# Layer 0's neighbour sums with the counts as the stationary operand, turned by DMA

## The chip, the cores and the metric

One core of one Trainium2 chip runs the whole kernel. The metric is device microseconds for one execution, the median of several runs.

## The reference, cut to what matters

A graph network on 1250 nodes of 512 features and 40000 edges: a layer norm, then four experts of two layers each. In each layer a node takes the mean of its neighbours' rows times one matrix, plus a bias, plus its own row times another matrix, then a ReLU. Each node keeps its two best experts by a gate.

```python
def sage_conv(h, W_l, b_l, W_r):
    aggr = segment_sum(h[src], dst, num_segments=n) * inv_deg
    return aggr @ W_l + b_l + h @ W_r
h = maximum(layernorm(x), 0.0)               # input of all experts
for e in range(4):
    h_e = relu(sage_conv(h,   Wl[e, 0], bl[e, 0], Wr[e, 0]))   # layer 0
    h_e = relu(sage_conv(h_e, Wl[e, 1], bl[e, 1], Wr[e, 1]))   # layer 1
out = x + sum over the node's top 2 experts of gate * h_e
```

## The kernel before, in words

The edges become a matrix of counts, `C3[source in tile, source tile, target]` (10 tiles of 128 nodes, the last of 98), built by one-hot matmuls. The neighbour sum is then a matmul with the counts. Every float operand is split into a high and a low f16 part, so a product takes three matmuls (`PAIRS`) and a sum over counts two.

The stages, in order:

- **Counting** (line 1389 on): PE makes 64 groups of counts and between them the own-row products of layer 0, `h @ Wr` for 4 experts x 10 tiles (`r_half`, line 1375). DVE moves each of the 40 results out as `Rout` (`r_out`, line 960) and SP stores it to `R_dram` (line 350).
- **Degrees** (lines 1415 to 1424): three pieces of 417 targets, ones as the stationary operand, 10 matmuls a piece. DVE makes the inverses `inv_bc`, spread over all partitions (lines 1130 to 1137).
- **Layer 0's neighbour sums** (lines 1466 to 1496): 12 pieces (4 feature blocks x 3 target pieces of 417 columns). The features `y` are stationary, the counts move; 20 matmuls a piece into a ring of 4 PSUM banks. The result stands already with features on the partitions. DVE scales it by `inv_bc` (line 1231), ACT writes the high half to `aT` (line 725), DVE the low half (line 1221). Between the pieces PE turns the counts, 10 blocks of 128x128 a piece (`ct_half`, line 1457), ACT copies them to `cts`, and SP stores them to `CT_dram` (line 377), from which layer 1 gathers. PE also turns the inverse degrees into a column (`inverse_columns`, line 1426) and makes the ranks (`ranks`, line 1433). On DVE, `gates_before_exp` (line 1139) stands after the second piece and `slots` (line 1174) after the fifth.
- **Layer 0's products** (line 1511 on): 40 tiles, k = 10 e + t, of 12 matmuls into a ring of 6 banks. DVE adds the own-row sum (line 1266), which SP has loaded back from `R_dram` into `h1` (`load_r`, line 355); ACT takes the ReLU as the high half (line 745), DVE the low half (`l0_low`, line 1252), SP stores the tile to `H_dram` (`store_h`, line 389). In the same loop the weights of layer 1 are prepared expert by expert: a load by POOL (`load_b`, `load_pair`), the largest value (`w1_max` on DVE, `bounds_T` on PE, `w1_row` on DVE, `spread_bound` on PE, `w1_scales` on DVE), then `w1_high` on ACT and `w1_low` on DVE in two halves. Each step has its place at a fixed k. `load_b(1)` goes into the same tile `W32b` as expert 0's weights and so waits for `w1_low(0)`.
- **Layer 1** (line 1541 on): 23 slots of 128 chosen (node, expert) pairs. For each: a gather of the node's counts (POOL), their turn by DMA (SP, `turn_counts`), `aggregate` on PE, the halves `ahl` (ACT, DVE), their turn by DMA (`turn_aggregate`), a gather of own rows from `H_dram` and their turn (`turn_own`), two products and the weighted addition to the output.

SP's queue and POOL's queue are each worked off in the order of the code: a wait in front holds back all transfers behind it.

Of the kernel before, what the change touches and what calls it, by code (L numbers as in the profile page):

```python
# [14 lines left out]
P = 128  # L15
# [11 lines left out]
def sage_moe_kernel(nc, x, src, dst, gate_W, gate_b, Wl, bl, Wr, out):  # L27
# [28 lines left out]
    NC = [(0, 417), (417, 417), (834, 416)]  # L56
    NCW = 417
# [6 lines left out]
    L0 = FC * len(NC)  # L64
# [5 lines left out]
    assert L0 % SLOTS == 0 and NT % 2 == 0  # L70

    with ExitStack() as ctx:
# [23 lines left out]
        cts = at("cts", 40960, [P, 3, NPAD], F16)  # L96
# [9 lines left out]
        aT = at("aT", 147456, [P, 2, FC, N], F16)  # L106
        csel_first = at("csel_first", 139264, [P, NT, P], F16)
# [25 lines left out]
        inv_bc = at("inv_bc", 200256, [P, N], F32)  # L133
# [97 lines left out]
        def W0(e):  # L231
# [10 lines left out]
        LG, IC, WT, WB = 64, 256, 384, 320  # L242
# [12 lines left out]
                 "slow_counted slow_read slow_evac C_ready deg_ps inv_ready invcol_ps ring_full agg0_scaled "  # L255
                 "agg0_hi agg0_lo w0max w0all w0scale wr_hi wr_lo r_full r_evac hotB_ready edge_cols "
                 "mean_ready dev_ready absB_ready ct_ps ct_evac ct_stored wl_hi wl_lo w1max w1max_T w1row w1all w1scale "
# [7 lines left out]
        R_RUNS = [(e, t, t + HALF) for e in range(3) for t in (0, HALF)] + [(3, 0, 2), (3, 2, HALF), (3, HALF, NT)]  # L265
        r_in = [sem(f"r_in{k}") for k in range(len(R_RUNS))]
        ct_out = [sem(f"ct_out{k}") for k in range(3)]
# [20 lines left out]

        def rows_of(e, t):
            return e * N + t * P, ROWS[t]  # L290
# [3 lines left out]
        def columns_of(i):  # L294
            return csel_first if i == 0 else csel[i % 2]
# [11 lines left out]
        def bound_row(e):  # L307

            return ps_a[1][0:1, WT:WT + P] if e == 0 else ps_z[0][0:1, 0:P]

        def bound_column(e):
            return ps_a[1][:, WB:WB + 1] if e == 0 else ps_z[1][:, 0:1] if e < E - 1 else ps_z[0][:, P:P + 1]
# [12 lines left out]
        def _(sp):  # L325
# [21 lines left out]
            for r in range(KT):  # L347
# [3 lines left out]
                if r == 2:  # L351

                    sp.dma_start(out, x).then_inc(S["out_init"], 16)
# [10 lines left out]
            sp.wait_ge(S["flag_ready"], 1)  # L364
            need_slow = sp.value_load(flag_i[:], min_val=0, max_val=1)
            for k in range(3):
                sp.wait_ge(r_stored[k], 16 * ((KT - 1 - k) // 3 + 1))
            sp.wait_ge(S["C_ready"], 1)
            sp.wait_ge(S["logits_ps"], 1)
            with sp.If(need_slow == 0):  # L370
                for i in range(4):
                    load_r(i)
            load_r(5)
            load_r(6)
            for j in range(NT):
                sp.wait_ge(S["ct_evac"], 2 * (j + 1))
                sp.dma_start(CT_dram[j * P:j * P + ROWS[j], :], cts[0:ROWS[j], j % 3, :]).then_inc(ct_out[j % 3], 16)
            with sp.If(need_slow != 0):
                for j in range(NT):
                    sp.wait_ge(S["rest_evac"], 3 * (j + 1))  # L380
                    sp.dma_start(CTr_dram[j * P:j * P + ROWS[j], :], cts[0:ROWS[j], j % 3, :]
                                 ).then_inc(rest_out[j % 3], 16)
                for k in range(3):
                    sp.wait_ge(rest_out[k], 16 * ((NT - 1 - k) // 3 + 1))
                sp.wait_ge(S["ring_full"], L0)
                for i in range(4):
                    load_r(i)
# [7 lines left out]
            for q in range(3):  # L395
                sp.wait_ge(ct_out[q], 16 * ((NT - 1 - q) // 3 + 1))
            load_r(4)
            def turn_counts(i):

                sp.wait_ge(ctg_in[i % 2], 16 * (i // 2 + 1))  # L400
                if i >= 3:
# [21 lines left out]
            for k in range(KT):  # L423
                store_h(k)
                if k == 24:
                    turn_counts(0)
                if k == 3 * NT:
# [5 lines left out]
                if k == 16:  # L433
                    sp.wait_ge(S["w1_lo"], 2)
                    load_r(7)
                    load_r(8)

            turn_counts(1)
            turn_counts(2)
# [1205 lines left out]
```

## Time and profile before

| | us |
|---|---|
| median of 3 runs | 618.71 (614.99 to 620.44) |
| the profiled execution, its own time | 623.08 |
| its span | 621.3 |
| counting ends, degrees begin | 208.8 |
| layer 0's products begin | 271.3 |
| layer 0's products end | 381.9 |
| steady slots of layer 1 begin | 405.9 |

A row of the timeline gives start, length, engine, line, operation and count, and in brackets how long the engine stood idle before it and what ended that. The chain of waits runs back from the last instruction and names at each step what released it. A line of the DMA issues ends with the median time from issue to landing.

### The profile page before, as it was taken

The page shows a single profiled execution, that of the slowest core. Times are in us where ns is not written, and L with a number is a line of the kernel's source. Part 1 is how long each engine was busy: PE and PEld are TensorE (multiplying, and loading weights), DVE is VectorE, ACT ScalarE, POOL GpSimd, SP SyncE. Part 2 cuts the span into 40 slices and gives each one's busy share as a digit, 9 for nine tenths or more (in the row PEclk, how much of TensorE's full clock was granted, in tenths as well). Part 3 has the DMA queues.
Part 4 walks back from the last instruction along what each step waited for, and adds up shares of the span by engine and source line. Part 5 has one row for each costly group of instructions (what it writes and reads, how often), then busy time and mean ns, then how long its engine had stood idle before and what let it go on. Part 6 is the DMA issues. An engine that isn't in the chain of part 4 may idle for free.

```text
span 621.3 us, 9453 instructions
## 1 busy us (share of the span) xinstructions
PE 559.9 (90%) x2891; PEld 276.8 (45%) x2891; DVE 359.8 (58%) x893; ACT 263.5 (42%) x527; POOL 129.5 (21%) x129
## 2 busy tenths in 40 slices
PE   2369879899999899999989997999999999999991
PEld 2244445545544446654434443444444444444440
DVE  7787998999999595937869777123111111011110
ACT  4749897989997033525342421031111111111110
POOL 2010000001000000771020010343443433433311
PEclk9999998979999898999979999999999999999997
DMA  8836543415111595266575485889999999998951
GB/s 256 259 106 238 190 161 102 171 64 187 64 69 52 181 353 169 82 198 191 207 273 177 159 282 180 147 172 175 182 192 172 171 193 174 170 195 166 172 79 18
DMA packets 120253, 104.83 MB, mean 169 GB/s; under 512 B 89760, under 2 KB 89760, under 8 KB 120128
## 3 DMA queue, kind: packets, MB, share of 16 engines
q1 hardware_dynamic: 107120, 64.26, 41.9%
q0 software_dynamic: 13072, 39.75, 23.8%
q8 instruction: 39, 0.64, 0.4%
q14 instruction: 22, 0.18, 0.1%
HBM read 52.42 MB, written 32.45 MB: 137 GB/s over the span
## 4 chain that ended last, share of the span: by engine, by line
PE 66%; DVE 15%; DMA 5%; issue 5%; ACT 3%; DVEq 2%; SPq 1%; POOL 0%; POOLq 0%; ACTq 0%
PE ps_a L1580 18%; PE ring L1572 14%; PE ps_z L1375 7%; PE ring L1533 5%; PE ring L1356 5%; PE ring L1479 5%; PE ps_a L1375 4%; PE ps_a L1533 4%; DVE hotA L1060 3%; DMA W32b<-in_L_gnn_Wr_dram 2%; DVEq L1071 2%; DVE inv_bc L1133 1%; DMA xs<-in_x_dram 1%; DVE C L1074 1%; DMA CT_dram<-cts 1%
## 5 line engine op out<-in xcount | busy, mean ns | idle before, releaser
L1299 DVE SCALAR_TENSOR_TENSOR ahl<-ring,tab,ahl 128x512 f16<-128x512 f32 x23 | 17.3, 751 | 148.4 <-ACT ahl L770 148.4
L679 ACT ACTIVATE zt<-iota,nslo_c 125x128 f16<-125x128 f16 x288 | 90.3, 386 | 9.6 <-PE ring L1356 4.8
L1572 PE MATMUL ring<-h,csel 128*128 (+1 forms) x396 | 89.1, 379 | 0.0
L1375 PE MATMUL ps_z<-Wr,hT 128*128 128x512 f16 (+1 forms) x312 | 76.8, 387 | 5.2 <-DVE Rout L968 5.2
L1060 DVE TENSOR_SCALAR hotA<-iota,col_c 125x160 f16<-125x160 f16 (+3 forms) x320 | 72.9, 293 | 0.5 <-issue 0.5
L770 ACT ACTIVATE ahl<-ring,tab 128x512 f16<-128x512 f32 x23 | 15.8, 687 | 119.6 <-PE ring L1572 115.3
L1580 PE MATMUL ps_a<-W,agT 128*128 x276 | 63.3, 379 | 0.9 <-DMA agT<-ahl 0.9
L1580 PE MATMUL ps_a<-W,hsel 128*128 x276 | 63.2, 379 | 0.0
L580 POOL DMA_INDIRECT out_dram<-tb,tab x23 | 38.1, 1658 | 119.4 <-ACT tb L756 105.0
L1572 PEld LDWEIGHTS ring<-h,csel 128*128 128x128 f16 (+1 forms) x396 | 38.8, 98 | 46.7
L1533 PE MATMUL ring<-W0ab,aT 128*128 128x512 f16 (+1 forms) x264 | 58.1, 379 | 0.0
L1356 PE MATMUL ring<-hotA,hotB 125*128 125x160 f16 (+3 forms) x320 | 54.5, 301 | 3.2 <-DVE hotB L1063 3.2
L682 ACT ACTIVATE hotB<-zt,ones 125x640 f16<-125x640 f16 x64 | 49.6, 775 | 2.1
L1375 PEld LDWEIGHTS ps_z<-Wr,hT 128*128 128x128 f16 (+1 forms) x312 | 31.1, 101 | 37.5 <-DVE Rout L968 6.1
L1479 PE MATMUL ring<-C,y 128*128 128x417 f16 (+1 forms) x240 | 46.1, 348 | 1.0 <-DVE inv_bc L1134 0.9
L756 ACT ACTIVATE tb<-tb,tab 128x512 f32<-128x512 f32 x23 | 16.6, 722 | 70.5 <-DVE tb L1292 70.5
L1375 PE MATMUL ps_a<-Wr,hT 128*128 128x512 f16 (+1 forms) x168 | 43.1, 399 | 3.2 <-DVE Wr L950 1.9
L1356 PEld LDWEIGHTS ring<-hotA,hotB 125*128 125x128 f16 x320 | 30.2, 99 | 27.5 <-DVE hotB L1063 3.7
L1580 PEld LDWEIGHTS ps_a<-W,agT 128*128 128x128 f16 x276 | 26.7, 97 | 33.9 <-issue 1.3
L1580 PEld LDWEIGHTS ps_a<-W,hsel 128*128 128x128 f16 x276 | 27.0, 98 | 32.6
L1533 PEld LDWEIGHTS ring<-W0ab,aT 128*128 128x128 f16 (+1 forms) x264 | 26.7, 101 | 29.9
L1292 DVE SCALAR_TENSOR_TENSOR tb<-ps_a,sc,b1all 128x512 f32<-128x512 f32 x23 | 17.2, 750 | 35.9 <-PE ps_a L1580 35.9
(251 smaller groups left out, 688.3 us busy)
## 6 DMA issues: line engine op xcount, KB each, us to landing
W<-in_L_gnn_Wl_dram POOLq DMA_DIRECT2D x10, 1024.0 KB, 6.4
R_dram<-Rout SPq DMA_DIRECT2D x36, 256.0 KB
H_dram<-h SPq DMA_DIRECT2D x36, 256.0 KB
W<-in_L_gnn_Wr_dram POOLq DMA_DIRECT2D x6, 1024.0 KB, 9.2
h<-R_dram SPq DMA_DIRECT2D x4, 1024.0 KB
h<-R_dram SPq DMA_DIRECT2D x3, 1280.0 KB, 11.5
C<-C SPq DMA_DIRECT2D x1, 2925.0 KB, 12.6
CT_dram<-cts SPq DMA_DIRECT2D x9, 320.0 KB, 2.5
```

Source lines behind the costliest of these rows:

```text
L580: nc.gpsimd.indirect_dma_start(out=out, out_offset=bass.IndirectOffsetOnAxis(ap=tab[:, i, 2:3], axis=0), in_=tb[:, i % 2, :], in_offset=No ...
L679: nc.scalar.activation(absB[:, g % 2, c, :], iota16[0:EP, 0:P], ACT.Abs, bias=nslo_c[:, c, g:g + 1]).then_inc(S["absB_ready"], 1)
L682: nc.scalar.activation(hotB[:, u, 0:n, :], absB[:, g % 2, 0:n, :], ACT.Relu, scale=-1.0, bias=ones32[0:EP, :]).then_inc(S["hotB_ready"], 1)
L1060: ins = V.tensor_scalar(hotA[:, u, c, 0:width], iota16[0:EP, 0:width], cols[:, c, gi], None, ALU.is_equal)
L1292: V.scalar_tensor_tensor(out=tb[:, i % 2, :], in0=ps_a[i % 2][:], scalar=sc[:, ALPHA, bass.ds(e_i, 1)], in1=b1all[:, bass.ds(e_i, 1), :].r ...
L1299: V.scalar_tensor_tensor(out=ahl[:, 1, :], in0=ring[i % 2][:], scalar=inv_of[:, i:i + 1], in1=ahl[:, 0, :], op0=ALU.mult, op1=ALU.subtract ...
L1356: mm = T.matmul(ring[u][:, 0:width], hotB[:, u, c, :], hotA[:, u, c, 0:width], start=(start and c == 0), stop=(stop and c == CH - 1))
L1375: mm = T.matmul(ps_r[r % 3][0:ROWS[t], :], hT[:, b, f, t * P:t * P + ROWS[t]], Wr16[:, e % 2, a, f, :], start=(f == 0 and n == 0), stop=(f ...
L1479: return T.matmul(ring[i % SLOTS][:, 0:w], y[0:r, k, t, c * P:(c + 1) * P], M3[0:r, t, n0:n0 + w], start=start, stop=stop)
L1533: mm = T.matmul(l0_ring[k % L0_SLOTS][0:r, :], aT[:, b, f, t * P:t * P + r], W0(e)[:, a, f, :], start=(f == 0 and n == 0), stop=(f == FC - ...
L1572: mm = T.matmul(total[:], columns[0:ROWS[s], s, :], hrow(s, b), start=False, stop=(s == NT - 1 and b == 1))
L1580: mm = T.matmul(ps_a[i % 2][:], left[:, b, f, :], W1[:, bass.ds(e_i, 1), a, m, f, :].rearrange("p o d -> p (o d)"), start=(first and f == ...
```

## The change

What it does:

- **Own-row products.** Those of experts 0 and 1 are written by `r_out` where `load_r` put them before (`own_sum`, in `h1`), with no store and no load. Those of experts 2 and 3 go by `R_dram` as before, 20 stores and 3 + 2 loads.
- **Degrees.** 100 matmuls of one column, counts stationary, give the degrees on the partitions; DVE takes the inverse on 10 columns. `inverse_columns` goes. `gates_before_exp` now stands ahead of the inverses.
- **Neighbour sums.** 10 tiles of 128 targets, counts stationary, 512 features moving, 20 matmuls a tile. ACT and DVE write the two halves, scaled, to `al` (6 buffers), and SP turns each tile by a DMA transpose to `aT[t]`. The counts are turned by 10 DMA transposes from `C3` into `cts`; `ct_half` on PE and its ACT copies go. `ranks` stands after the first tile, `slots` after the second.
- **Transfers.** The counts are stored in two DMAs, after the last turn; then come the loads of own-row sums for expert 2 and the first two tiles of expert 3. Those come ahead of `store_h` in SP's queue. POOL's `load_pair(5)` (layer 0's weights of experts 2 and 3) waits for the turned nodes.
- **Layer 1's weights.** `w1_max(0)` to `w1_scales(0)` go from the neighbour sums into the products; for expert 0 all steps stand later, for expert 1 two or three tiles later, and for expert 2 PE's and DVE's places are the same.
- **Into layer 1.** Counts of slots 0 to 2 have a buffer each and are turned at k = 24, 24 and 33; `spread_bound(3)` stands after the first `aggregate`; `w1_high(3)` and `w1_low(3)` two slots later.

The diff, cut to its core (a line of "..." marks what is left out):

```diff
@@ sync: own-row sums
-            for r in range(KT):
+            sp.wait_ge(S["r_evac"], 3)
+            sp.dma_start(out, x).then_inc(S["out_init"], 16)
+            for r in range(HOME * NT, KT):
                 e, t = r // NT, r % NT
                 sp.wait_ge(S["r_evac"], r + 1)
                 sp.dma_start(R_dram[e, t, 0:ROWS[t], :], Rout[0:ROWS[t], r % 3, :]).then_inc(r_stored[r % 3], 16)
...
@@ sync: turns, stores, loads
+            def turn_count_rows(s):
+                sp.dma_start_transpose(cts[:, :, s * P:(s + 1) * P], C3[:, s, 0:NPAD]).then_inc(ct_in[s], 16)
+            def turn_nodes(t):
+                sp.wait_ge(S["agg0_hi"], t + 1)
+                sp.wait_ge(S["agg0_lo"], t + 1)
+                sp.dma_start_transpose(aT[t][:].rearrange("p a c n -> p (a c) n"),
+                                       al[t % AL][0:TURN[t]].rearrange("p a d -> p (a d)")).then_inc(aT_in[t], 16)
+            turn_count_rows(0)
+            turn_count_rows(1)
+            for t in range(NT):
+                turn_nodes(t)
+                if t + 2 < NT:
+                    turn_count_rows(t + 2)
+            for s in range(NT):
+                sp.wait_ge(ct_in[s], 16)
+            sp.dma_start(CT_dram[0:(NT - 1) * P].rearrange("(j p) n -> p j n", p=P), cts[:, 0:NT - 1, :]
+                         ).then_inc(S["ct_out"], 16)
+            sp.dma_start(CT_dram[(NT - 1) * P:N, :], cts[0:TAIL, NT - 1, :]).then_inc(S["ct_out"], 16)
...
+            sp.wait_ge(S["ct_out"], 32)
+            for i in range(3):
+                load_r(i)
...
                 if k == 24:
                     turn_counts(0)
+                    turn_counts(1)
+                if k == 33:
+                    turn_counts(2)
...
-                if k == 16:
+                if k == 18:
                     sp.wait_ge(S["w1_lo"], 2)
-                    load_r(7)
-                    load_r(8)
-
-            turn_counts(1)
-            turn_counts(2)
+                    load_r(3)
+                    load_r(4)
@@ gpsimd
-            pool.wait_ge(S["wl_lo"], 2)
-            load_pair(5)
             for s in range(NT, TOP_K * NT):
                 place(s)
+            pool.wait_ge(S["wl_lo"], 2)
+            for t in range(NT):
+                pool.wait_ge(aT_in[t], 16)
+            load_pair(5)
             pool.wait_ge(S["w1_lo"], 1)
             load_b(1)
@@ scalar
+            act.wait_ge(S["inv_ready"], 2)
+            for t in range(NT):
+                r = ROWS[t]
+                if t in (1, 4):
+                    wl_high((1, 4).index(t))
+                act.wait_ge(S["ring_full"], t + 1)
...
+                nc.scalar.activation(al[t % AL][0:r, 0, :], ring[t % SLOTS][0:r, :], ACT.Copy,
+                                     scale=inv_col[0:r, t:t + 1]).then_inc(S["agg0_hi"], 1)
...
-                if k in (0, 16, 26):
-                    w1_high((0, 16, 26).index(k))
-                if k in (5, 10):
-                    wl_high(2 + (5, 10).index(k))
+                if k in (5, 18, 26):
+                    w1_high((5, 18, 26).index(k))
+                if k in (7, 12):
+                    wl_high(2 + (7, 12).index(k))
@@ vector
+            gates_before_exp()
+            dve.wait_ge(S["deg_ps"], 1)
+            inverse_degrees(slice(0, P), slice(0, NT - 1), 1)
+            inverse_degrees(slice(0, TAIL), slice(NT - 1, NT), 2)
+            for t in range(NT):
...
+                V.scalar_tensor_tensor(out=al[t % AL][0:r, 1, :], in0=ring[t % SLOTS][0:r, :],
+                                       scalar=inv_col[0:r, t:t + 1], in1=al[t % AL][0:r, 0, :],
+                                       op0=ALU.mult, op1=ALU.subtract).then_inc(S["agg0_lo"], 1)
+                if t == 0:
+                    gates_after_exp()
+                if t == 1:
+                    slots()
+                if t == 3:
+                    wl_low(0)
+                if t == 5:
+                    wl_low(1)
...
-                if k in (13, 23):
-                    w1_row(1 + (13, 23).index(k))
-                if k in (15, 25):
-                    w1_scales(1 + (15, 25).index(k))
-                if k in (9, 20, 36):
-                    w1_max(1 + (9, 20, 36).index(k))
+                if k in (2, 15, 23):
+                    w1_row((2, 15, 23).index(k))
+                if k in (4, 17, 25):
+                    w1_scales((4, 17, 25).index(k))
+                if k in (0, 12, 20, 36):
+                    w1_max((0, 12, 20, 36).index(k))
                 for m in range(2):
-                    if k - m in (2, 17, 27):
-                        w1_low((2, 17, 27).index(k - m), m)
-                if k in (6, 11):
-                    wl_low(2 + (6, 11).index(k))
+                    if k - m in (6, 19, 27):
+                        w1_low((6, 19, 27).index(k - m), m)
+                if k in (8, 13):
+                    wl_low(2 + (8, 13).index(k))
@@ tensor
+            def degrees(some):
+                for t in range(NT):
+                    r = ROWS[t]
+                    for n, (M3, s) in enumerate(some):
+                        mm = T.matmul(ps_z[0][0:r, t:t + 1], M3[0:ROWS[s], s, t * P:t * P + r],
+                                      ones16[0:ROWS[s], 0:1], start=(n == 0), stop=(n == len(some) - 1))
...
-                    return T.matmul(ring[i % SLOTS][:, 0:w], y[0:r, k, t, c * P:(c + 1) * P],
-                                    M3[0:r, t, n0:n0 + w], start=start, stop=stop)
+                    return T.matmul(ring[t % SLOTS][0:r, :], M3[0:ROWS[s], s, t * P:t * P + r],
+                                    y[0:ROWS[s], k, s, :], start=start, stop=stop)
...
-                if i >= 2:
-                    ct_half(2 * (i - 2))
-                    ct_half(2 * (i - 2) + 1)
...
-                if k in (14, 24):
-                    bounds_T(1 + (14, 24).index(k))
-                if k in (16, 26):
-                    spread_bound(1 + (16, 26).index(k))
+                if k in (3, 16, 24):
+                    bounds_T((3, 16, 24).index(k))
+                if k in (5, 18, 26):
+                    spread_bound((5, 18, 26).index(k))
                 if e == 0:
-                    pe.wait_ge(S["agg0_lo"], L0 - sum(n0 >= t * P + r for n0, _ in NC))
+                    pe.wait_ge(aT_in[t], 16)
...
             bounds_T(E - 1)
-            spread_bound(E - 1)
...
             aggregate(0, e_0)
+            spread_bound(E - 1)
```

## Rows read from the trace of the kernel before

**Rows 1.** The page, busy time, share of the span and instructions of each engine

```profile
PE 559.9 (90%) x2891; PEld 276.8 (45%) x2891; DVE 359.8 (58%) x893; ACT 263.5 (42%) x527; POOL 129.5 (21%) x129
```

**Rows 2.** Windows: length, then PE, PEld, DVE, ACT, POOL busy (instructions), PEclk, DMA share, GB/s

```profile
216.00:271.30 55.30, 53.88 (x386) 32.47 (x384) 40.82 (x112) 22.02 (x34) 17.93 (x18) 0.97 0.61 204
...
290.00:303.00 13.00, 13.00 (x62) 6.19 (x60) 10.29 (x15) 5.36 (x7) 1.59 (x2) 1.00 0.88 286
...
405.90:621.30 215.40, 202.21 (x937) 91.27 (x935) 36.79 (x45) 33.16 (x44) 76.97 (x61) 0.98 0.90 159
```

**Rows 3.** Waits, every engine: who waited for what, us in total, times, longest

```profile
DVE Rout L968 <- issue: 0.2, 1, 0.2
```

**Rows 4.** Timeline of PE: gates, degrees, inverse columns, first products of layer 0

```profile
38.00 1.90 PE L1330 MATMUL ps_a<-gW,hT 128*128 128x8 f16 x64
...
209.11 3.10 PE L1422 MATMUL ps_a<-C,ones 128*128 128x417 f16 x9
...
233.53 2.34 PE L1429 MATMUL ps_a<-ident,inv_bc 1*128 1x1 f32 x20
...
271.26 10.53 PE L1533 MATMUL ring<-W0ab,aT 128*128 128x512 f16 x48
```

**Rows 5.** The chain of waits: start, length, what; lines 1462 to 1533 and one load

```profile
236.45 5.25 PE ring L1479 x20
...
245.78 0.56 PE ps_z L1462 x10
246.34 3.53 PE ring L1479 x20
...
291.09 11.50 DMA W32b<-in_L_gnn_Wr_dram
...
334.89 5.18 PE ps_a L1533 x24
```

**Rows 6.** Timeline of DVE: first and last of `gates_before_exp` (35), of `slots` (35)

```profile
225.91 0.18 DVE L1143 TENSOR_SCALAR logit<-ps_a 128x36 f32<-128x36 f32 x1
...
232.03 0.18 DVE L1165 CAST wins<-wins 128x40 f16<-128x40 f32 x1
...
242.81 0.15 DVE L1179 TENSOR_SCALAR tot_i<-ps_a 128x4 int32<-128x4 f32 x1
...
249.05 0.18 DVE L1216 CAST slot_i<-slot_k 128x20 int32<-128x20 f32 x1
```

**Rows 7.** DMA issues: count, median us from issue to landing

```profile
Hg<-H_dram,tab POOLq DMA_INDIRECT x23, 4.4
agT<-ahl SPq DMA_TRANSPOSE x23, 4.4
```

**Rows 8.** Timelines of ACT, DVE and PE in layer 0's products

```profile
279.32 3.70 ACT L656 ACTIVATE W<-W32b,sc 128x4096 f16<-128x4096 f32 x1
...
287.67 2.34 DVE L1004 SCALAR_TENSOR_TENSOR W<-W32b,sc,W 128x2048 f16<-128x2048 f32 x1
...
315.71 0.58 PE L1455 MATMUL ps_z<-bound,ones_row 1*128 1x1 f32 x2 [2.72 <-DVE bound L992]
316.22 8.31 PE L1533 MATMUL ps_a<-W0ab,aT 128*128 128x512 f16 x24
...
332.36 0.75 DVE L1266 SCALAR_TENSOR_TENSOR ring<-ring,sc,h 98x512 f32<-98x512 f32 x1
...
334.88 4.41 DVE L984 TENSOR_REDUCE wmx<-W 128x1 f32<-128x4096 f32 x1
...
339.91 0.27 PE L1451 MATMUL ps_z<-ident,wmx 128*1 128x128 f32 x1
```

**Rows 9.** Timelines of PE and POOL between layer 0 and layer 1

```profile
381.87 0.27 PE L1451 MATMUL ps_z<-ident,wmx 128*1 128x128 f32 x1
...
388.05 1.04 POOL L515 DMA_INDIRECT Hg<-H_dram,tab  x1 [25.49 <-DMA H_dram<-h]
...
400.68 5.34 PE L1580 MATMUL ps_a<-W,hsel 128*128 x24
```

## What the change will do to the time

> **What bounds the kernel now.** I read the page first: PE is busy for 90% of the span [rows 1]. Then the windows by stage: PE is busy for 53.9 of 55.3 us in the neighbour sums and for 202.2 of 215.4 us in layer 1's slots [rows 2]. The reader is to see that from the degrees to the end the kernel is one queue on PE, so PE instructions taken out shorten the time one for one, and a step moved elsewhere costs only where PE then waits for it. The chain of waits says the same: it runs through lines 1479, 1462 and 1533 of PE, and leaves PE for a weight load, 11.5 us [rows 5]. Last I read the timelines around the places where PE does stand still: 2.72 us at line 1455 in layer 0's products, followed by matmuls at a lower clock [rows 8], and the passage into layer 1 [rows 9].
>
> The change touches four stretches. I call the start of layer 0's products S (271.3 before [rows 4]) and their end T (381.9 before [rows 9]).
>
> **Own-row products kept in SBUF: 0.** 20 stores and their loads go, and 17 waits of `r_out` on a store. All the idle time before `r_out` that is not put down to an engine is 0.2 us [rows 3], so no store held DVE up. The instruction that writes is the same. The work that hides the stores is counting itself. Bounds: 0 to a gain of 0.2.
>
> **Degrees and neighbour sums: 62.5 us become 49.4.** Before, the stretch runs from about 208.8, just ahead of the first row of the degrees, to 271.3 [rows 4].
>
> - Degrees: 100 matmuls of one column, each with its own 128x128 weights. Nearest row: 64 matmuls of 8 columns with other weights each time took 1.9 us, 30 ns each [rows 4]. That gives 3.0 us; at half the clock, 5.4 or more. The clock is low there: nine matmuls of 417 columns took 3.10 us [rows 4], 344 ns each, against 176 later (3.53 over 20) [rows 5]. I take 4.0, bounds 2.7 and 5.4.
> - Sums: 200 matmuls of 512 columns. A product tile has the same form, weights changed at each matmul, and 24 took 5.18 us, 216 ns each [rows 5]; so 43.2 us. Before: 240 of 176 ns, 42.4. By themselves the sums lose 0.8.
> - Gone from PE: ten sets of turned count blocks at 0.56 us [rows 5], 5.6 us, and `inverse_columns`, 2.34 us [rows 4].
> - `ranks` stays, 0.5 us.
> - Clock: the piece right after the tiny matmuls took 5.25 us instead of 3.53 [rows 5]. The new degrees are tiny matmuls too, so I charge the first tile the same 1.7 us; bounds 0 and 3.5.
>
> Sum 4.0 + 43.2 + 0.5 + 1.7 = 49.4, against 62.5: a gain of 13.1, bounds 10 and 16. S moves to 258.2.
>
> What must not stall it: `gates_before_exp` now stands ahead of the inverses, 6.3 us on DVE [rows 6], from 208.8 to 215.1; PE needs it at `ranks`, after the degrees and a tile, at about 218. `slots`, 6.4 us [rows 6], stands after tile 1's low half, from about 225 to 232; PE needs tile 1's bank back for tile 5, at about 235, and tile 2's for tile 6, at 239. Both fit, by 3 us or more; without that cover the excess would fall on PE. Queued behind `slots` on DVE is the low half of tile 2.
>
> **The turns by DMA: 0 while they keep up.** 20 DMA transposes go into SP's queue, one pair per 4.3 us of PE. A turn lands 4.4 us after its issue [rows 7], but that isn't its share of the queues: in layer 1 three turns, two gathers and a scatter fit into each slot of 9.4 us (215.4 over 23) at a DMA share of 0.90 [rows 2], so a turn costs 3.1 us at the very most. 20 turns are then at most 62 us from 208.8, to 271; the last aggregate tile is first read by PE at k = 9, S + 23.3 = 281.5. Covered by 10 us.
>
> **Layer 0's products: 110.6 us become 114.6.** 40 tiles of 2.59 us are 103.6 [rows 5]; before, the remaining 7.0 were the 2.72 idle, 3.0 of low clock (8.31 instead of 5.3 for 24) [rows 8], and 1.3 of small things.
>
> - Moved transfers. The counts' store (3.2 MB) leaves at about S + 3, then on SP the loads for expert 2 and a part of 3 (3.0 MB), and behind both every `store_h` and the table's load. At the 286 GB/s of the stretch 290 to 303 [rows 2] that is 22 us, S + 25; the loads are first read at k = 20, S + 52. The stores of h are needed only at T, the table by gathers whose turns come at k = 24. POOL's `load_pair(5)`, behind the last aT at about S + 6, moves 2.1 MB; with a load time of 11.5 us [rows 5] it is in at S + 17.5, and ACT wants it at k = 7, S + 21. Cover 3.5 us; beyond it ACT and behind it DVE stall.
> - Expert 1's weights. `w1_high(0)` now starts after k = 5: 15.5 + 1.4 for sum and ReLU, plus 3.70 [rows 8], S + 20.6. Two `w1_low` of 2.34 and a tile step between (two steps took 2.5 us, 332.36 to 334.88) [rows 8]: S + 26.5. The load of `W32b` leaves, second half 1 us later, and takes 11.5 [rows 5]: S + 39.1. `w1_max(1)`, 4.41 [rows 8], ends at S + 43.5; PE stands at `bounds_T(1)` (k = 16) from S + 41.4: 2.1 us. Then DVE has three steps, `wl_low(3)` and `w1_row(1)`, 6.7 us, to S + 50.2; PE is at `spread_bound(1)` (k = 18) at S + 48.7: 1.5 us more. After it the same 3.0 us of low clock as before. Low end: a load of 7.5 us gives no wait, since DVE itself reaches `w1_max(1)` only at S + 35; high end: a load twice as long gives 15.
> - Expert 2's check. `w1_max(2)` ended 0.6 us ahead of `bounds_T(2)` (334.88 + 4.41 against 339.91) [rows 8]. Now the chain starts at k = 18, not 16: PE has 5.2 us less, DVE two steps, 2.5 us, less to do. It is 2.1 us late; with the clock, 1.0 more (bounds 0 and 3.0).
>
> Sum 103.6 + 1.3 + 2.1 + 1.5 + 3.0 + 2.1 + 1.0 = 114.6: a loss of 4.0, bounds a gain of 3.6 and a loss of 15.
>
> **Into layer 1: 24.0 us become 20.2.** From T to the end of the two own-row products (400.68 + 5.34 = 406.0) [rows 9]. `aggregate(0)` and `(1)` no longer wait for DVE's `w1_row(3)`. What ends last next is the own rows: the gather starts at 388.05, T + 6.2, after the last store of h [rows 9], lands 4.4 later, its turn 4.4 after that [rows 7] (agT's row stands for own rows too): T + 15.0. Two own products of 2.59 follow: T + 20.2. Gain 3.8, bounds 2 and 6. Slots 3 to 23 are PE's as before.
>
> **Sum.** 13.1 - 4.0 + 3.8 = 12.9 us off the profiled execution's 623.08 (span 621.3 and 1.8 around it): 610.2. The median of the runs shown lies 4.4 lower, 618.71; less 12.9 it gives 605.8, say **606**.
>
> **Rivals.**
>
> - A, no stall for weights: the load is in by S + 35 and only the late check of expert 2 is left. 606 less 7.6 is **598**. For: the loads into layer 0 are spread. Against: the row that I have is 11.5 us.
> - B, the load of `W32b` meets the moved transfers and takes 23 us: 11.5 more on PE, **617**. For: the counts' store, the loads and a backlog of `store_h` stand on SP at the time.
> - C, the other side: the turns fall behind. If they go one after another, each holding the path for t, the last aT lands at 208.8 + 20 t, and PE waits at k = 9 from t = 3.6 us on; from t = 4.6 the wait, 19.6 us, makes it slower by over 1%. With t = 5: 308.8, 27.3 us of wait, **633**; `load_pair(5)` waits behind it too. Against: at most 3.1 us in layer 1. [...]
> - D, the change doesn't do what it says: the tiny degree matmuls leave the clock low for two more tiles, 8.6 us: **615**.
>
> **How the numbers follow.** The forecast (600 to 612) has a chance of 0.57, A 0.15, B 0.16, C 0.08, D 0.04. About 1% is what a measurement of this kernel can tell from no change: 612.5 and 624.9. Faster: the forecast, A and a fifth of B and D, 0.76. Within 1%: the rest of B and D, 0.16. Slower: C, 0.08. The range 596 to 617 leaves out C, the far end of B and the best of A.
>
> **What would show it.** Right: degrees and sums in 47 to 52 us, no PE wait on DVE in them; an idle of 2 to 5 us before line 1455's successor at k = 16 to 18 and about 2 us at k = 24; from the last product of layer 0 to the third aggregate about 20 us. Wrong: PE waiting for aT, ACT's `wl_high(2)` waiting for its load, or a layer 0 over 120 us.

## The result and the profile after

The changed kernel takes 612.78 us (median of 4 runs, 611.72 to 613.32) against 619.58 for the kernel before (4 runs, 614.99 to 621.07): a ratio of 0.989, interval 0.986 to 0.993. It is faster by 6.8 us, where 12.9 were forecast. The profiled execution took 612.42 us, its span is 610.7.

The windows by stage of the changed kernel: stretch, length, then busy time and count of PE, PEld (PE's weight loads), DVE, ACT and POOL, granted clock, DMA share, GB/s. They are the degrees, what follows them, the neighbour sums, layer 0's products, the passage into layer 1, and layer 1's slots with the end.

```profile
210.49:213.87 3.38, 3.38 (x100) 3.30 (x100) 2.86 (x20) 0.00 (x0) 1.49 (x2) 0.50 0.89 81
213.87:221.88 8.01, 0.01 (x2) 0.01 (x1) 3.25 (x21) 0.24 (x1) 0.00 (x0) 0.50 0.98 227
221.88:267.54 45.66, 45.66 (x221) 21.09 (x221) 17.38 (x50) 9.98 (x11) 20.80 (x21) 0.96 0.79 125
267.54:376.68 109.14, 105.79 (x490) 48.78 (x489) 88.64 (x114) 37.62 (x44) 11.60 (x14) 1.00 0.82 271
376.68:395.49 18.81, 17.11 (x81) 7.74 (x79) 5.88 (x16) 3.29 (x5) 5.02 (x5) 1.00 0.72 176
395.49:610.70 215.21, 202.25 (x937) 91.35 (x935) 36.81 (x45) 33.90 (x44) 76.09 (x61) 0.98 0.92 160
```

The second row is the news: for 8.0 us PE does nothing, while the DMA share is 0.98. The timeline of PE shows what stands around it; it answers to [rows 4].

```profile
204.43 1.18 PE L1384 MATMUL ring<-hotA,hotB 125*128 125x480 f16 x5
210.49 3.39 PE L1447 MATMUL ps_z<-ones,C 128*128 128x1 f16 x100 [4.88 <-DVE done_mark L1166]
221.88 6.44 PE L1486 MATMUL ring<-y,C 128*128 128x512 f16 x20 [8.00 <-issue]
228.66 39.04 PE L1486 MATMUL ring<-y,C 128*128 128x512 f16 x180
267.54 7.93 PE L1532 MATMUL ring<-W0ab,aT 128*128 128x512 f16 x36
275.98 0.27 PE L1472 MATMUL ps_z<-ident,wmx 128*1 128x128 f32 x1 [0.51 <-DVE wmx L1020]
```

`<-issue` says that PE waited for no engine and no data that the profile shows. Two things come together in these 8 us. In the code, a branch lies between the degrees and the sums, which the cut of the diff ahead of the prediction left out and the prediction did not cost:

```diff
+            with pe.If(need_slow == 0):
+                degrees([(C3, s) for s in range(NT)])
+            with pe.Else():
+                degrees([(M3, s) for M3 in (C3, R3) for s in range(NT)])
```

Behind the 100 matmuls PE jumps over 200 that don't run. The kernel before had a skipped block of 10 matmuls in each of its three degree pieces, behind the first matmul (L1416 below), and PE did not stand still there. Timeline of PE before, which also has the wait ahead of the degrees:

```profile
208.80 0.35 PE L1416 MATMUL ps_a<-C,ones 128*128 128x417 f16 x1 [2.30 <-DVE done_mark L1127]
212.00 0.56 PE L1416 MATMUL ps_z<-C,ones 128*128 128x417 f16 x1
212.35 2.10 PE L1422 MATMUL ps_z<-C,ones 128*128 128x417 f16 x9
```

A long jump isn't always paid for: behind the sums PE jumps, before and after the change, over a block of 100 matmuls, and the row of 267.54 has no idle. Why that one is free isn't shown; ahead of it stand matmuls of 0.22 us each (39.04 / 180), ahead of the other some of 0.03. In the queues, SP's first two turns and POOL's load of `W32b` start at 210.3 and 210.6. The DMA issues of 203 to 226 us give their time to landing, and the DMA queues of 214 to 222 us show one row more than transfers:

```profile
W32b<-in_L_gnn_Wr_dram POOLq DMA_DIRECT2D x1, 1024.0 KB, 12.7
cts<-C SPq DMA_TRANSPOSE x2, 11.2
```

```profile
DMA packets 935, 1.88 MB, mean 235 GB/s; under 512 B 507, under 2 KB 507, under 8 KB 934
q0 software_dynamic: 443, 1.75, 89.5%
q1 hardware_dynamic: 491, 0.12, 9.9%
q8 instruction: 1, 0.02, 0.8%
```

The page has the queues named `instruction` for the whole execution (packets, MB, share of 16 DMA engines), and the DMA queues of 219.36 to 220.45 show one packet alone, beside the data of `q0` and `q1`:

```profile
q8 instruction: 40, 0.66, 0.4%
q14 instruction: 22, 0.18, 0.1%
```

```profile
q8 instruction: 1, 0.02, 6.2%
```

That is 16 KB a packet on `q8` and 8 KB on `q14`. The trace has packets on `q8` at 212.53 and at 219.36; the second has landed at 220.45, and its 1.09 us are 6.2% of what 16 engines have in that time, one engine's. PE goes on at 221.88, 1.4 us later. That made the theory to be tested. The name is all that the trace says of what a packet holds, and it doesn't say which engine a packet is for.

### The profile page after: what moved, and what is told of

Same layout as the page of the kernel before. It is cut to its first block, busy times and chain, and to the rows that moved or that the text cites. A ratio compares the mean times of both kernels' runs of the same rounds, so it can differ in the third digit from the quotient of the medians.

```text
span 610.7 us, 9196 instructions
## 1 busy us (share of the span) xinstructions
PE 543.9 (89%) x2801; PEld 264.1 (43%) x2801; DVE 343.5 (56%) x874; ACT 252.8 (41%) x505; POOL 128.0 (21%) x129
## 4 chain that ended last, share of the span: by engine, by line
PE 67%; DVE 17%; issue 6%; DMA 4%; ACT 3%; DVEq 2%; POOL 0%; SPq 0%; POOLq 0%
PE ps_a L1578 19%; PE ring L1570 14%; PE ring L1486 7%; PE ps_z L1403 7%; PE ring L1384 5%; PE ring L1532 5%; PE ps_a L1403 4%; DVE hotA L1096 3%; PE ps_a L1532 3%; DVE wmx L1020 2%; DMA W32b<-in_L_gnn_Wr_dram 2%; DVEq L1107 2%; DVE wmx L963 1%; DVE C L1110 1%; ACT W L694 1%
## 5 line engine op out<-in xcount | busy, mean ns | idle before, releaser
L1570 PE MATMUL ring<-h,csel 128*128 x360 | 81.0, 379 | 0.0
L1570 PEld LDWEIGHTS ring<-h,csel 128*128 128x128 f16 x360 | 35.2, 98 | 42.5
L1486 PE MATMUL ring<-y,C 128*128 128x512 f16 (+1 forms) x200 | 45.5, 391 | 8.0 <-issue 8.0
L775 ACT ACTIVATE h<-ring 128x512 f16<-128x512 f32 (+1 forms) x28 | 16.7, 596 | 53.6 <-DVE ring L1294 53.6
```

The source lines that it names most:

```text
L775: nc.scalar.activation(h1[0:ROWS[t], e, t, 0, :], l0_ring[k % L0_SLOTS][0:ROWS[t], :], ACT.Relu).then_inc(S["l0_hi"], 1)
L1486: return T.matmul(ring[t % SLOTS][0:r, :], M3[0:ROWS[s], s, t * P:t * P + r], y[0:ROWS[s], k, s, :], start=start, stop=stop)
L1570: mm = T.matmul(total[:], columns[0:ROWS[s], s, :], hrow(s, b), start=False, stop=(s == NT - 1 and b == 1))
```

## The experiments

In the texts on record, J is the theory that PE's instructions behind the jump come late, and K its rival, that something in the sums themselves holds PE. The kernel before ran beside them each time; its medians were 621.3, 620.3, 617.7 and 620.0 us, single runs from 615.4 to 624.2.

**Without the branch.** Only the fast side is kept: `degrees([(C3, s) for s in range(NT)])`.

> The degrees without the branch (the sums over the rest counts, which these inputs do not need, are left out). The changed kernel stands idle on PE for 8.0 us between the last degree matmul and the first neighbour sum, and the profile names nothing that it waited for. Theory J: PE jumps there over the other side of the branch (200 matmuls) and stands until its instructions are fetched. Then the idle falls from 8.0 to under 0.5 us and the time from 612.8 to about 605. Rival K: what it stands for is something of the neighbour sums themselves (operands, banks, the engine's own queue after 100 tiny matmuls): the idle stays at 7 to 8 us and the time at 612 to 613.

606.38 us (605.51 to 606.67), ratio 0.978 (0.973 to 0.982). Timeline of PE:

```profile
210.05 3.39 PE L1447 MATMUL ps_z<-ones,C 128*128 128x1 f16 x100 [4.60 <-DVE done_mark L1166]
213.30 6.05 PE L1483 MATMUL ring<-y,C 128*128 128x512 f16 x20
379.02 4.03 PE L1575 MATMUL ps_a<-W,agT 128*128 x12 [2.12 <-DMA agT<-ahl]
```

The idle is gone, though all transfers start as before (the two turns land in 10.6 us, the load in 12.2). Packets come here too, at 212.2 and 219.0, and PE doesn't stop for them. So neither the sums nor their data held PE, and K falls. The last row is a small price elsewhere: PE waits 2.12 us for `agT`, and the next 12 matmuls take 4.03 us at a granted clock of 0.67 instead of 2.76 at 1.00 in the changed kernel; the passage is 20.9 us here and not 18.8.

**The turns later.** One line: SP's first two turns wait until the first sum is done.

```diff
+            sp.wait_ge(S["ring_full"], 1)
             turn_count_rows(0)
```

> The branch stays; the first two turns of counts on SP wait for the first neighbour sum, so that only POOL's load of W32b is on the DMA queues when PE jumps. Theory J with contention by the turns (the fetch stands behind the turns): idle 8.0 falls to 0.5 to 3 us. Theory J with contention by the load: stays at 6 us or more. Theory J by the length of the jump alone: stays at 8. Rival K: 8.

**The load later.** The same wait on POOL, ahead of `load_b(0)`.

> The branch stays; POOL's load of W32b waits for the first neighbour sum, so that only the two turns are on the DMA queues when PE jumps. Contention by the turns: the two turns alone should land in 4 to 6 us instead of 11, so that the idle falls to 1 to 4 us and ends with their landing. Contention by the load: idle under 1.5 us. Length of the jump alone, or rival K: 8.

They gave 610.3 and 609.02 us, one run each. Timelines of PE, the first row of the turns-later kernel, the second of the load-later kernel:

```profile
219.49 6.40 PE L1487 MATMUL ring<-y,C 128*128 128x512 f16 x20 [6.06 <-issue]
217.36 6.07 PE L1487 MATMUL ring<-y,C 128*128 128x512 f16 x20 [3.54 <-issue]
```

With the load alone in the queues the idle is 6.06 us, with the turns alone 3.54, with both 8.00.

**Both later.** Both waits at once; the branch stays, nothing is left out.

> The changed kernel with its branch around the degrees kept as it is, and both groups of transfers taken away from its end: SP's first two turns and POOL's load of W32b wait until PE has finished the first neighbour sum. Theory J2 (PE's 8.0 us of idle behind the degrees are the instructions after the skipped block arriving late because the transfers fill the queues; with one group moved it was 6.06 and 3.54): idle under 1.5 us, span about 604, time 605 to 607, as without the branch (606.38). Rival L (the length of the jump alone is worth the idle, and the transfers only lengthen it a little): idle of 3 us or more, time 608 or above. If the turns are late by being held until 216, PE would wait for a turned tile at the products; by the landing of 3.8 us per turn it does not.

606.63 us (606.51 to 607.59), ratio 0.978 (0.973 to 0.982). The idle is 2.64 us, between the two theories. Timeline of PE, then the DMA queues from 210 to 216 us:

```profile
209.40 3.38 PE L1449 MATMUL ps_z<-ones,C 128*128 128x1 f16 x100 [4.66 <-DVE done_mark L1168]
215.43 7.37 PE L1488 MATMUL ring<-y,C 128*128 128x512 f16 x20 [2.64 <-issue]
```

```profile
DMA packets 2, 0.03 MB, mean 5 GB/s; under 512 B 0, under 2 KB 0, under 8 KB 0
q8 instruction: 2, 0.03, 2.5%
```

In six microseconds nothing moves but two instruction packets of 16 KB each, at 210.8 and 212.6, and PE still stands for 2.64 us. So the jump alone costs 2.64 (2.22 in the run into layer 1 below, which has the same two waits) and the full queues 5.4 more. The packets show it as well: the last two lie 6.8 us apart with both groups in the queues, 5.6 with the load alone, 2.5 with the turns alone and 1.8 with neither. No turn comes too late for it: layer 0's products take 108.7 us. That this kernel is as fast as the one without the branch, which has no idle, comes from elsewhere: in its profile counting ends 0.7 us earlier, and the passage takes 18.9 us and not 20.9.

**Ten short jumps.** For the one block of 200, one skipped block of 10 matmuls in each tile's degrees, as the pieces of the kernel before had them:

```diff
+                    if s == 1:
+                        with pe.If(need_slow != 0):
+                            for q in range(NT):
+                                T.matmul(ps_z[0][0:r, t:t + 1], R3[0:ROWS[q], q, t * P:t * P + r],
+                                         ones16[0:ROWS[q], 0:1], start=False, stop=False)
```

> The far jump is replaced by ten short ones: in each target tile's ten degree matmuls a skipped block of ten for the rest counts, as the kernel before has them in its three pieces. Nothing is left out. Theory J: no idle of 8 us, at most 10 x 0.1 us for the ten branches: 605 to 606.5. Rival K: 612 to 613. If every taken branch costs a fetch under load, ten of them cost as much as one or more: 612 or above.

608.39 us (607.66 to 609.38), ratio 0.981 (0.976 to 0.986). The degrees of this kernel on PE:

```profile
211.60 2.06 PE L1451 MATMUL ps_z<-ones,C 128*128 128x1 f16 x60 [0.16 <-issue]
215.38 1.60 PE L1451 MATMUL ps_z<-ones,C 128*128 128x1 f16 x29 [1.72 <-issue]
216.83 6.47 PE L1485 MATMUL ring<-y,C 128*128 128x512 f16 x20
```

1.9 us of idle (0.16 and 1.72) instead of 8.0, with the queues full. In all, 100 matmuls are skipped here and not 200.

**A longer jump.** The skipped block twice as long, `(C3, R3, C3, R3)`; it never runs.

> The changed kernel with the skipped block twice as long: 400 matmuls instead of 200 behind the branch, none of which runs. If the idle grows with the distance jumped, it goes from 8.0 to about 16 us and the time to 620. If what counts is that the target is not there and two instruction packets have to come through the queues (212.5 and 219.3 in the changed kernel, the first sum 2.6 behind the second), it stays at 8 us within 1.5 and the time at 611 to 614.

614.54 us in one run, just over the 614 expected. PE:

```profile
220.45 4.02 PE L1486 MATMUL ring<-y,C 128*128 128x512 f16 x9 [7.30 <-issue]
225.63 4.05 PE L1486 MATMUL ring<-y,C 128*128 128x512 f16 x11 [1.16 <-issue]
```

8.5 us in two pieces: the idle doesn't grow with the distance. The second piece stands inside a sum, where there is no long jump; there, too, an instruction packet came just before (223.2).

**The slow side ahead.** The two sides exchanged, with PE's three waits moved into both, so that the long jump comes right after counting, while PE waits for DVE anyway:

```diff
+            with pe.If(need_slow != 0):
+                degrees([(M3, s) for M3 in (C3, R3) for s in range(NT)])
+            with pe.Else():
+                degrees([(C3, s) for s in range(NT)])
```

> The changed kernel with the two sides of the branch around the degrees exchanged and PE's three waits moved into both sides, nothing left out and no transfer moved. The side that does not run now stands ahead, so PE jumps over it right after counting, at about 206, while it has to wait for DVE until 210 anyway, and falls through behind the degrees. Theory (the 8.0 us are the way of instruction packets behind a jump): the idle between degrees and first sum is under 1 us even with both groups of transfers in the queues, span about 603.5 to 605, time 605 to 607, as without the branch (606.38). Rival (it is the transfers that hold PE in some other way, the branch being only where it shows): 6 us of idle or more, time 611 or more.

A miss: 610.16 us (608.48 to 612.06), ratio 0.984 (0.979 to 0.989). PE:

```profile
211.54 2.09 PE L1447 MATMUL ps_z<-ones,C 128*128 128x1 f16 x73 [6.52 <-issue]
218.95 1.44 PE L1447 MATMUL ps_z<-ones,C 128*128 128x1 f16 x27 [5.32 <-issue]
```

The idle behind the degrees went, but it came back within them: after 73 matmuls PE stands until 218.95, 1.3 us behind the end of a packet on `q8`. DVE's mark, at 209.56, came 2 us before PE began. With the jump ahead of the degrees, 5.32 us of idle are left.

**DVE's gap.** In the changed kernel DVE sets `done_mark` at 210.25, and stands idle for 2.46 us before it. Here 20 waits that are already met are put back into its fast branch, where the waits on the stores had been:

```diff
+                if 3 <= r < HOME * NT + 3 and not staged:
+                    dve.wait_ge(S["C_zero"], 16)
```

> The changed kernel with 20 waits on DVE, already met, put back into the fast branch of the own-row products of experts 0 and 1, where the kernel before had its waits on the stores. DVE stands idle for 2.46 us after counting, between the end of its branch and the row of ones; before it was 0.6. If that comes from the place or the number of DVE's instructions in the branch, the gap falls to about 0.6 and the degrees begin 1.8 us earlier, 611. If it comes from the transfers that start at the same moment, it stays at 2.2 to 2.5.

611.0 us in one run. DVE, then PE:

```profile
207.39 0.17 DVE L1167 MEMSET ones_row<- 1x128 f32 x1
```

```profile
207.74 0.60 PE L1449 MATMUL ps_z<-ones,C 128*128 128x1 f16 x18 [2.42 <-DVE done_mark L1168]
210.25 2.91 PE L1449 MATMUL ps_z<-ones,C 128*128 128x1 f16 x82 [1.92 <-issue]
220.49 6.92 PE L1488 MATMUL ring<-y,C 128*128 128x512 f16 x20 [7.32 <-issue]
```

DVE's gap is gone, here and in the two kernels below that have the same waits, with 20 instructions more in DVE's branch; the transfers stand where they stood in the code. PE begins the degrees 2.75 us earlier and reaches the sums only 1.39 us earlier, because it now stands still for 1.92 us after 18 matmuls.

**All at once**, and **slow side ahead with the other two.** The first joins both transfers later, short jumps and the DVE waits, the second both transfers later, the exchanged sides and the DVE waits.

> Everything at once, nothing of the computation left out: both groups of transfers held until the first neighbour sum is done, ten short skipped blocks of ten matmuls for the one long one, and the 20 met waits on DVE that took its 2.46 us gap away. Theory (instruction packets arrive late behind a long jump and behind full queues): idle between the first degree matmul and the first sum under 1.5 us against 8.0, DVE's gap under 0.6, first sum about 3.5 us earlier than in e6_both_later, span about 602, time 602.5 to 604.5. If the 2.64 us left in e6_both_later comes from something else than the jump, it is still there and the time is 605 or more.

> e11_slow_first with the 20 met waits on DVE (done_mark 2.75 us earlier) and both groups of transfers held until the first neighbour sum is done; nothing left out. Theory: the jump at about 205.5 has its instructions by 208.5, so PE begins the degrees at about 208 instead of 210 and stands nowhere for over 1 us up to the first sum, which begins at 211.5 to 213; span 601.5 to 603.5, time 603 to 605. If the packets come one behind another whatever the queues hold, as in e9_all_three, the earlier start is lost again in idles of 1.5 to 2 us among the degrees and the time is that of e11_slow_first, 606.

607.61 us (604.98 to 608.59), ratio 0.980, and 607.42 us (605.75 to 608.48), ratio 0.981: two more misses, and neither can be told from 606.63 with both transfers later. The gains don't add up. In the first, PE:

```profile
210.18 0.23 PE L1455 MATMUL ps_z<-ones,C 128*128 128x1 f16 x3 [1.66 <-issue]
214.18 1.58 PE L1455 MATMUL ps_z<-ones,C 128*128 128x1 f16 x29 [1.56 <-issue]
```

With an earlier start PE's idles come sooner, and each ends 1.4 us behind a packet on `q8` (here they landed at 208.8 and 212.8); the first sum begins at 215.62, as in the kernel with both transfers later. In the second PE begins the degrees at 212.17, 4.7 us behind the mark. The queues were not yet empty there: from 208.2 to 210.3 the DMA share is 0.35, mostly the last store of own-row products, and the packet of 208.2 took 2.1 us to land, where those of the table below took 0.9 to 1.4. Why a jump right behind counting's own branch costs that much stays open.

**Into layer 1.** Both later, and `spread_bound(3)` put back ahead of the first `aggregate`.

> e6_both_later with the spreading of expert 3's bound put back ahead of the first aggregate of layer 1, as in the kernel before. The prediction put this move and the turns at 3.8 us of gain. If the order on PE is what made the passage into layer 1 shorter, the passage (last product of layer 0 to the end of the own-row products) goes from 18.8 back towards 22 to 24 us and the time up by 3 to 5 us on that of e6_both_later. If the three buffers of counts, turned earlier, were the reason, it stays at 18.8.

612.86 us in one run, 6.2 more. PE:

```profile
374.70 0.58 PE L1478 MATMUL ps_z<-bound,ones_row 1*128 1x1 f32 x2 [2.96 <-DVE bound L1030]
376.07 0.60 PE L1565 MATMUL ring<-h,csel_first 128*128 x1 [0.79 <-issue]
376.89 5.92 PE L1573 MATMUL ring<-h,csel_first 128*128 x18
```

The passage takes 24.3 us (371.47 to 395.75) instead of 18.9: the wait, a short idle, and 5.92 us for 18 matmuls at a granted clock of 0.68, where the kernel with both transfers later took 4.05 at 1.00. In this profile the order on PE carries the whole of this part's gain; the three buffers of counts, turned earlier, were still there and gave nothing by themselves.

**The kernel before, once more**, for a second profile.

> The kernel before, once more, for a second profile beside the 623.08 us one, since its times fall into two groups near 617.5 and 621.5 us and the changed kernel's do not. If one stretch carries the 4 us, the two profiles differ there (layer 1's slots by contention of the transfers, or a clock piece in the neighbour sums); if this profile is at 621 or more too, the stretches should agree to 0.5 us with the first and nothing is learnt.

620.96 us. Windows of layer 0's products and of the passage:

```profile
270.06:378.87 108.81, 106.35 (x488) 49.36 (x487) 84.25 (x111) 37.83 (x46) 15.08 (x17) 0.98 0.63 213
378.87:403.79 24.92, 20.09 (x81) 8.36 (x80) 5.87 (x16) 4.00 (x6) 5.03 (x5) 0.86 0.75 164
```

The products took 1.8 us less than in the profile that the prediction was worked out against, the passage 0.9 more, and counting ended 1.2 earlier. Part of what that profile charges to stages is the luck of one execution.

The packets side by side, over the degrees and the first sum. "Goes on" is the end of an idle of PE that no engine or transfer ended; all times in us from each kernel's start.

| kernel | idle of PE | last instruction packet, start to end | goes on | behind the packet's end |
|---|---|---|---|---|
| changed | 8.00 | 219.36 to 220.45 | 221.88 | 1.4 |
| turns later | 6.06 | 216.96 to 218.04 | 219.49 | 1.4 |
| load later | 3.54 | 214.81 to 215.91 | 217.36 | 1.4 |
| both later | 2.64 | 212.63 to 214.02 | 215.43 | 1.4 |
| both later, bound spread ahead | 2.22 | 213.69 to 214.64 | 216.06 | 1.4 |
| short jumps | 1.72 | 212.75 to 213.97 | 215.38 | 1.4 |
| longer jump, first | 7.30 | 217.91 to 219.01 | 220.45 | 1.4 |
| longer jump, second | 1.16 | 223.20 to 224.17 | 225.63 | 1.5 |
| slow side ahead | 5.32 | 216.52 to 217.61 | 218.95 | 1.3 |
| DVE waits, first | 1.92 | 207.66 to 208.83 | 210.25 | 1.4 |
| DVE waits, second | 7.32 | 217.94 to 219.05 | 220.49 | 1.4 |
| all at once, first | 1.66 | 207.85 to 208.78 | 210.18 | 1.4 |
| all at once, second | 1.56 | 211.84 to 212.80 | 214.18 | 1.4 |
| slow side ahead with the other two | 0.72 | 212.77 to 213.72 | 214.98 | 1.3 |

Fourteen idles of 0.7 to 8.0 us end 1.3 to 1.5 us behind the end of an instruction packet, whether that came at 208.8 or at 224.2. Two fit less well: where the jump comes right after counting, the degrees begin at 211.54 and 212.17, 1.7 and 1.9 us behind the end of the last packet; what else PE does there stays open. And `<-issue` alone is no sign of such a packet: of the short idle into layer 1, 0.79 us above and 1.06 in the first profile of before, the last packet of this queue lies over 10 us back. Each edit of PE's program may also shift it against the packets, which no run separates; moving the transfers leaves that program as it is. That PE stands in these idles because its instructions are late is my reading of the fourteen and of the runs with and without the branch; no trace shows it.

## Why the prediction was right or wrong

The direction was right and the size was off by half. Stage by stage, in us of the profiled executions:

| | before | predicted | after |
|---|---|---|---|
| PE's last count to the degrees' start | 2.3 | 2.3 | 4.9 |
| degrees and neighbour sums | 62.5 | 49.4 | 57.05 |
| layer 0's products | 110.6 | 114.6 | 109.1 |
| into layer 1 | 24.0 | 20.2 | 18.8 |
| slots | 215.4 | 215.4 | 215.2 |

The misses set each other off in part. The degrees and the wait ahead of them came 10.2 us worse than the sum had it, the products 5.5, the passage 1.4 and counting 0.9 better; that the time lies no further from the forecast is luck.

- **The step that failed: degrees and neighbour sums.** Its terms held: the degrees took 3.39 us (4.0 in the sum), the sums with `ranks` and the slow first tile 45.66 (45.4). What was missing is the 8.0 us between them. The prediction costed the matmuls that run and not the jump over those that don't, and it costed the turns and the load by the time at which their own readers want them. That they lengthen an idle of PE behind the jump had no term, no bound and no rival. Taking either cause away shows it: without the branch the idle is gone (606.4 us), with the transfers moved 2.64 of the 8.0 us are left (606.6). The prediction's own sign for this stretch, 47 to 52 us, is missed by it; of the waits that it named as signs of being wrong none came. Its upper bound for the degrees, 5.4 at half the clock, does not follow from its rows (twice 3.0 is 6.0), and the matmuls did not double: at a granted clock of 0.50 they took 34 ns each, where the row that it used, 30 ns each, stood at 1.00. Window of that row, before:

```profile
38.00:39.90 1.90, 1.90 (x69) 1.90 (x68) 1.83 (x9) 1.90 (x2) 0.00 (x0) 1.00 0.04 9
```

- **Own-row products: put at 0, wrong by 2.6 us.** The stores indeed cost nothing. But with the waits taken out of DVE's branch (20; the 17 of the prediction are those that stay), DVE stood 2.46 us behind it, and PE's wait ahead of the degrees grew from 2.30 to 4.88: they began at 210.49 instead of 208.80, with counting over 0.9 us earlier. The run with met waits in their place shows that it isn't the stores or their data.
- **The turns by DMA: right.** Between 222 and 268 us a turn of nodes or of counts landed in 3.8 us (4.4 supposed), and PE waits for `aT` nowhere. Rival C did not come true (its wait at t = 4.6 would be 19.3 us and not 19.6). A turn of nodes is eight blocks of 128x128, one of counts ten. The turns' price is one that no row of before showed: with the first two of them in the queues beside the load PE's idle was 8.00 us, without them 6.06.
- **Layer 0's products: a loss of 4.0 foreseen, a gain of 1.5 measured.** The weights' chain was timed well: the load came in 10.0 us, `w1_max(1)` waited 2.42 us for it and ended at S + 43.3 (43.5 foreseen). Timelines of DVE, then PE:

```profile
306.37 4.42 DVE L1020 TENSOR_REDUCE wmx<-W32b 128x1 f32<-128x4096 f32 x1 [2.42 <-DMA W32b<-in_L_gnn_Wr_dram]
329.07 4.41 DVE L1020 TENSOR_REDUCE wmx<-W 128x1 f32<-128x4096 f32 x1
333.40 2.34 DVE L1040 SCALAR_TENSOR_TENSOR W<-W32b,sc,W 128x2048 f16<-128x2048 f32 x1
```

```profile
310.84 0.27 PE L1472 MATMUL ps_z<-ident,wmx 128*1 128x128 f32 x1 [0.51 <-DVE wmx L1020]
317.41 0.38 PE L1476 MATMUL ps_z<-bound,ones_row 1*128 1x1 f32 x2 [1.12 <-DVE bound L1028]
340.10 0.38 PE L1476 MATMUL ps_z<-bound,ones_row 1*128 1x1 f32 x2 [1.12 <-DVE bound L1028]
```

  PE came 1.4 us later to k = 16 than figured, so its wait is 0.51 and not 2.1. At k = 24 I had DVE's order wrong: `w1_max(2)` runs before the second `w1_low`, not after it, and PE waits only at `spread_bound(2)`. The waits are 3.3 us in all (with 0.51 at k = 3) where 5.7 were foreseen. And the 4.0 us of low clock did not come: behind idles of 1.12 us the granted clock is 1.00 over the whole stretch, where behind the 2.72 us of before it was 0.64 over the 24 matmuls of 8.31 us [rows 8]. So rival A came nearer in time (107.0 us for the stretch), though its condition, a load that is in by S + 35, did not hold: this one was in at S + 38.8. B, a load of twice the time, did not come.
- **Into layer 1: right in size, with another last step.** 18.8 us against 20.2, and the run with the old order puts 5.4 us on it (3.8, bounds 2 to 6). What ends last is not the own rows, as foreseen, but the turn of the first aggregates: PE waits 1.70 us for `agT` and goes on at 387.71, 4.7 us after that turn was issued.
- **The base.** The sum of stretches was made against a profile of 623.08 us and taken off a median of 618.7. By the profiles the gain is 10.7 us, by the medians 6.8, because the profile of before lies 3.5 us above its median of 619.58 and that of after 0.4 below its own. The second profile of before places some of it: 1.8 us in the products, where the low clock of [rows 8], which the sum kept as a constant of 3.0, cost only 1.5 us (6.76 for the 24 matmuls, at a granted clock of 0.79, behind an idle of 2.46).
- **Rival D** had the size of the shortfall and not its cause: only the first tile is slow (6.44 at a granted clock of 0.69 against 39.04 / 9 = 4.34 at 1.00): 2.1 us, where the sum had 1.7.

The lowest median of a kernel that computes everything is that of the changed one with both groups of transfers held until the first sum is done: 606.63 us, ratio 0.978 (0.973 to 0.982), against 0.989 (0.986 to 0.993) for the change as it was made.

## What to carry to other kernels

An edit on the engine that sets the end is costed with the instructions that it skips as well as those that it runs: where a jump over a long block stands on the path, ask which transfers start at that moment. The transfers here had two prices, the time at which their readers want them, and PE's idle behind the jump while they ran, 8.00 us with both groups in the queues and 2.64 with neither; holding the two groups until the first sum was done gained 6 us. And a sum of stretches from one profiled execution should be taken off that execution alone, with a second profile beside it where the times spread by 1%.

## What the runs showed of the hardware

- The page of the changed kernel lists packets named `instruction` among the DMA queues, 40 of 16 KB on `q8` and 22 of 8 KB on `q14`. Fourteen idles of PE ended 1.3 to 1.5 us behind the end of a packet on `q8`. With the DMA share at 0.98 (213.87 to 221.88) the last packet came 6.8 us behind the one before it, with nothing else in the queues (both later, 210 to 216) 1.8 us.
- A jump over 200 matmuls was followed by 2.64 us of idle on PE with both groups held and by 8.0 with both in the queues; one over 400 by 8.5, ten jumps over 10 each by 1.9, both with full queues. A jump over 100, behind the sums, was followed by no idle that the rows show.
- DVE shows the like: 2.46 us of idle behind its branch in the changed kernel, 2.2 to 2.5 in eight of the others, gone in the three in which 20 instructions more stood in it. Each of the nine idles ended 1.35 to 1.53 us behind the end of a packet of 8 KB on `q14` (208.64 and 210.14 in the changed kernel). That these idles hang on such packets is not shown.
- Granted clock: idles of 1.70 us (changed) and 1.82 us (both later) on PE were followed by 12 matmuls in 2.76 us at 1.00, one of 2.12 us (without the branch) by 12 in 4.03 us at 0.67. Matmuls of one or eight columns with other weights each time took 34 ns at a granted clock of 0.50 and 30 at 1.00.
